# Quantising the last feed-forward's weights early, and a combination stage that only gathers

**Profiler page.** How to read it: one execution, slowest core, us unless ns; L and a number is a source line. 1 busy time by engine, 2 the same in 40 slices (tenths; PEclk the granted TensorE clock), 3 DMA queues, 4 the chain that set the end, 5 groups by cost and what they waited for, 6 DMA issues and landing times. The chain is left out here.

```text
span 2231.4 us, 27149 instructions
## 1 busy us (share of the span) xinstructions
PE 1653.2 (74%) x8480; PEld 954.2 (43%) x8502; DVE 1758.9 (79%) x2275; ACT 1143.2 (51%) x1765; POOL 1337.3 (60%) x648
## 2 busy tenths in 40 slices
PE   5666757656538548999799998999989991005998
PEld 1222213222217435676466654666556660003554
DVE  3999999999965836998589867888578885856886
ACT  4675766766633014443444445555455550734776
POOL 0779788779953003888088844888368884652111
PEclk7888888989976569999999998999989996557999
DMA  6346546447552820000000432444424227650000
GB/s 218 117 162 202 183 154 231 145 158 248 179 196 76 160 68 11 10 10 15 33 11 1 149 135 97 157 166 156 161 102 156 86 72 289 190 159 2 23 25 29
DMA packets 127144, 264.63 MB, mean 119 GB/s; under 512 B 44546, under 2 KB 48386, under 8 KB 121794
## 3 DMA queue, kind: packets, MB, share of 16 engines
q1 hardware_dynamic: 93890, 184.24, 24.7%
q0 software_dynamic: 11520, 37.76, 5.8%
q10 hardware_dynamic: 21600, 40.90, 4.9%
HBM read 180.41 MB, written 82.44 MB: 118 GB/s over the span
## 5 line engine op out<-in xcount | busy, mean ns | idle before, releaser
L470 POOL TENSOR_TENSOR ssm_hs<-ssm_hs,ssm_Cs 128x1024 f32<-128x1024 f32 x128 | 314.7, 2458 | 146.5 <-DVE ssm_hs L433 142.5
L470 POOL TENSOR_TENSOR moe_hs<-moe_hs,moe_Cs 128x1024 f32<-128x1024 f32 x128 | 301.4, 2355 | 98.5 <-DVE moe_hs L433 97.5
L433 DVE TENSOR_TENSOR_SCAN moe_hs<-moe_dA,moe_bu 128x1024 f32<-128x1024 f32 x128 | 292.6, 2286 | 20.0 <-ACT moe_dA L347 10.1
L433 DVE TENSOR_TENSOR_SCAN ssm_hs<-ssm_dA,ssm_bu 128x1024 f32<-128x1024 f32 x128 | 292.7, 2287 | 17.3 <-ACT ssm_dA L347 0.5
L460 POOL TENSOR_TENSOR moe_U<-moe_U,moe_hs 128x1024 f32<-128x1024 f32 x128 | 302.0, 2360 | 6.0
L280 PE MATMUL ssm_pY<-ssm_hs,ssm_ident 128*128 128x512 f32 x512 | 276.9, 668 | 2.8 <-POOL ssm_hs L470 2.8
L1195 PE MATMUL moe_pgu<-moe_xsh,all_Wreg 128*128 128x256 f16 x1408 | 255.3, 279 | 12.8 <-DVE moe_hsl L1440 11.3
L1245 PE MATMUL moe_pgu<-all_Wreg,moe_xth 128*128 x1280 | 243.6, 313 | 0.0
L258 PE MATMUL ssm_pB<-ssm_bc,ssm_sel 96*128 96x512 bf16 x128 | 54.7, 427 | 204.9 <-DVE ssm_bu L424 204.6
L1195 PE MATMUL moe_pgu<-moe_xsl,all_Wreg 128*128 128x256 f16 x704 | 196.9, 280 | 0.0
L665 POOL TENSOR_TENSOR ssm_wlo<-ssm_wst,ssm_whi 128x1360 f16<-128x1360 f32 x64 | 186.5, 2914 | 0.0
(11 more groups left out here) (238 smaller groups left out, 3457.7 us busy)
## 6 DMA issues: line engine op xcount, KB each, us to landing
ssm_wst<-in_w_all SPq DMA_DIRECT2D x64, 680.0 KB, 4.9
w_hi<-ssm_whi SPq DMA_DIRECT2D x64, 340.0 KB, 2.3
w_lo<-ssm_wlo SPq DMA_DIRECT2D x64, 340.0 KB, 3.1
y_d<-moe_yo ACTq DMA_DIRECT2D x80, 256.0 KB
all_Wreg<-w_hi SPq DMA_DIRECT2D x16, 1088.0 KB
all_Wreg<-w_lo SPq DMA_DIRECT2D x16, 1088.0 KB
ssm_Cs<-c_d SPq DMA_DIRECT2D x64, 256.0 KB, 5.6
gate_Y<-y_ssm ACTq DMA_DIRECT2D x8, 1024.0 KB, 9.2
```

The lines of the kernel that those rows point to most:

```text
L433: self.nc.vector.tensor_tensor_scan(self.hs[:, j, :, :].rearrange("p k t -> p (k t)"), self.dA[:, q, :, :].rearrange("p k t -> p (k t)"), ...
L470: self.nc.gpsimd.tensor_tensor(self.hs[:, j, :, :], self.hs[:, j, :, :], self.Cs[:, i:i + 1, :].to_broadcast([P, HC, L]), ALU.mult)\
```

**Old kernel.**

| what | value |
|---|---|
| median of 3 runs | 2232.67 us (2230.44 to 2234.99) |
| profiled execution | 2233.23 us, span 2231.4 us |
| busy, share of the span | PE 74%, DVE 79%, ACT 51%, POOL 60% |
| gate of layer 0 | about 654 to 726 us of the span |
| routing | about 728 to 788 us |
| combination | about 1860 to 1979 us |

**Reference program.**

```python
def _quant_weight(w):
    scale = jnp.mean(jnp.abs(w)) + EPS
    wq = jnp.clip(jnp.round(w / scale), -1.0, 1.0)
    return (wq, scale)
...
def _L1_ffn_ref(x, w_gate, w_up, w_down):          # w_gate, w_up: 2048 x 512, w_down: 512 x 2048, f32
    gate = jax.nn.silu(_qlinear(x, w_gate))
    up = _qlinear(x, w_up)
    return _qlinear(gate * up, w_down)
...
x = x + _L0_xattn_ref(ctx_1024, _layernorm(x, axis=-1), ...)
x = x + _L0_ffn_ref(_layernorm(x, axis=-1), ...)     # 16 experts, top 4, and the shared expert
x = x + _L1_xattn_ref(ctx_1024, _layernorm(x, axis=-1), ...)
x = x + _L1_ffn_ref(_layernorm(x, axis=-1), ...)
return x
```

**Modification.** The three matrices are quantised earlier by a new class: w_gate and w_up beside the gate of layer 0, w_down beside the routing. ScalarE sums the magnitudes (Abs with an accumulator), scales and rounds; GpSimd clips; the bf16 result is stored to DRAM. The combination loads it from there with three DMAs, has no arithmetic on weights any more, and gathers into 16 places instead of 8.

```diff
+class Ternary:
+    def __init__(self, nc, m, d, r, mats):
+        self.nc, self.r, self.mats = nc, r, mats
+        self.src = [d["w_gate"].rearrange("(k p) n -> p k n", p=P), d["w_up"].rearrange("(k p) n -> p k n", p=P),
+                    d["w_down"].rearrange("(g k p) n -> p g k n", k=4, p=P)]
+        self.W = m.sb("tw", [P, len(mats), 4, IF])
+        self.q = m.sb("tq", [P, 2, IF], BF16)
+        self.rest = m.sb("trest", [P, 2, IF], BF16)
+        self.sum = m.sb("tsum", [P, len(mats), 4])
+        self.tot = m.sb("ttot", [P, len(mats)])
+        self.inv = m.sb("tinv", [P, len(mats)])
+        self.rnd = m.sb("trnd", [P, 2])
+        self.pa = m.ps("tpa", [P, 4])
+        self.w_in = [m.sem(f"tw_in{i}") for i in range(4 * len(mats))]
+        self.rnd_rdy = m.sem("trnd_rdy")
+        self.abs_rdy = m.sem("tabs_rdy")
+        self.tot_rdy = m.sem("ttot_rdy")
+        self.all_rdy = m.sem("tall_rdy")
+        self.sc_rdy = m.sem("tsc_rdy")
+        self.up_rdy = m.sem("tup_rdy")
+        self.clip_rdy = m.sem("tclip_rdy")
+        self.q_rdy = m.sem("tq_rdy")
+        self.q_out = [m.sem(f"tq_out{i}") for i in range(2)]
+    def act_load(self, act, z, k):
+        w = self.W[:, z, k, :]
+        if self.mats[z] == 2:
+            w = w.rearrange("p (k n) -> p k n", k=4)
+        act.dma_start(w, self.src[self.mats[z]][:, k]).then_inc(self.w_in[4 * z + k], 16)
+    def act_abs(self, act, z, k):
+        j = 4 * z + k
+        act.wait_ge(self.w_in[j], 16)
+        if j >= 2:
+            act.wait_ge(self.abs_rdy, j - 1)
+        self.nc.scalar.activation(self.rest[:, j % 2, :], self.W[:, z, k, :], ACT.Abs,
+                                  accum_out=self.sum[:, z, k:k + 1]).then_inc(self.abs_rdy, 1)
+    def act_up(self, act, z, k):
+        if k == 0:
+            act.wait_ge(self.rnd_rdy, 2)
+            act.wait_ge(self.sc_rdy, 2 * z + 2)
+        w = self.W[:, z, k, :]
+        self.nc.scalar.activation(w, w, ACT.Identity, bias=self.rnd[:, 0:1],
+                                  scale=self.inv[:, z:z + 1]).then_inc(self.up_rdy, 1)
+    def act_out(self, act, z, k):
+        j = 4 * z + k
+        act.wait_ge(self.clip_rdy, j + 1)
+        if j >= 2:
+            act.wait_ge(self.q_out[j % 2], 16 * (j // 2))
+        self.nc.scalar.activation(self.q[:, j % 2, :], self.W[:, z, k, :], ACT.Identity,
+                                  bias=self.rnd[:, 1:2]).then_inc(self.q_rdy, 1)
+    def store(self, eng, z, k):
+        j = 4 * z + k
+        eng.wait_ge(self.q_rdy, j + 1)
+        eng.dma_start(self.r["wq_d"][self.mats[z]][:, k, :], self.q[:, j % 2, :]).then_inc(self.q_out[j % 2], 16)
+    def stored(self, eng):
+        for j in range(2):
+            eng.wait_ge(self.q_out[j], 16 * 2 * len(self.mats))
+    def pool_clip(self, pool, z, k):
+        w = self.W[:, z, k, :]
+        pool.wait_ge(self.up_rdy, 4 * z + k + 1)
+        self.nc.gpsimd.tensor_scalar(w, w, ROUND + 1.0, ROUND - 1.0, ALU.min, ALU.max).then_inc(self.clip_rdy, 1)
+    def dve_start(self, dve):
+        self.nc.vector.memset(self.rnd[:, 0:1], ROUND).then_inc(self.rnd_rdy, 1)
+        self.nc.vector.memset(self.rnd[:, 1:2], -ROUND).then_inc(self.rnd_rdy, 1)
+    def dve_total(self, dve, z):
+        dve.wait_ge(self.abs_rdy, 4 * (z + 1))
+        self.nc.vector.reduce_sum(self.tot[:, z:z + 1], self.sum[:, z, :], AX.X).then_inc(self.tot_rdy, 1)
+    def pe_total(self, pe, z, ones):
+        pe.wait_ge(self.tot_rdy, z + 1)
+        self.nc.tensor.matmul(self.pa[:, z:z + 1], ones, self.tot[:, z:z + 1], start=True, stop=True).then_inc(self.all_rdy, 1)
+    def dve_scale(self, dve, z):
+        V, wsc = self.nc.vector, self.r["wsc"][:, self.mats[z]:self.mats[z] + 1]
+        dve.wait_ge(self.all_rdy, z + 1)
+        V.tensor_scalar(wsc, self.pa[:, z:z + 1], 1.0 / (H * IF), EPS, ALU.mult, ALU.add).then_inc(self.sc_rdy, 1)
+        dve.wait_ge(self.sc_rdy, 2 * z + 1)
+        V.reciprocal(self.inv[:, z:z + 1], wsc).then_inc(self.sc_rdy, 1)
...
+        if l == 0:
+            ones = m.sb("ones", [P, P])
+            Q = Ternary(nc, m, d, r, (0, 1))
...
                 sp.dma_start(ident[:], d["ident"]).then_inc(loaded, 16)
                 if l == 0:
                     sp.dma_start(wr[:], d["w_router"].rearrange("(k p) n -> p k n", p=P)).then_inc(loaded, 16)
+                    sp.dma_start(ones[:], d["ones"]).then_inc(loaded, 16)
                     for i in range(TT):
                         sp.wait_ge(xn_rdy, i + 1)
                         sp.dma_start(r["xn_d"][i * P:(i + 1) * P, :], xn[:, i % 4, :]).then_inc(xn_out[i % 4], 16)
                     for q in range(4):
                         sp.wait_ge(xn_out[q], 16 * TT // 4)
-            NLOAD = 32 if l == 0 else 16
+            NLOAD = 48 if l == 0 else 16
             @block.vector
             def _(dve):
                 nc.vector.memset(eps[:], EPS).then_inc(eps_rdy, 1)
+                if l == 0:
+                    Q.dve_start(dve)
                 for i in range(TT):
                     nc.vector.bn_stats(st[:, 0, i, :], X[:, i, :]).then_inc(st_rdy, 1)
                 for i in range(TT):
...
                 for b in range(B):
                     if l == 0:
                         layernorm(b)
+                        if b in (0, 2):
+                            Q.dve_total(dve, b // 2)
+                            Q.dve_scale(dve, b // 2)
                     if b + 2 < B:
                         add(b + 2)
...
                 for b in range(B):
                     own = slice(b * KC, (b + 1) * KC)
                     act.dma_start(Y[:, own, :], y_ssm.rearrange("(i p) t -> p i t", p=P)[:, own, :]).then_inc(y_in[b], 16)
+                if l == 0:
+                    for j in range(8):
+                        Q.act_load(act, j // 4, j % 4)
                 act.wait_ge(eps_rdy, 1)
                 act.wait_ge(mv_rdy, TT)
                 nc.scalar.activation(sd[:, 0, :], mv[:, :, 1], ACT.Sqrt, bias=eps[:]).then_inc(sd_rdy, 1)
...
                         if i >= 4:
                             act.wait_ge(lg_rdy, i - 3)
                         nc.scalar.copy(xT[:, i % 4, :, :], pn[i % 2][:]).then_inc(xT_rdy, 1)
+                        if b == 0:
+                            Q.act_up(act, 0, c)
+                        if b == 1:
+                            Q.act_out(act, 0, c)
+                            Q.act_abs(act, 1, c)
+                            Q.store(act, 0, c)
+                        if b == 2:
+                            Q.act_up(act, 1, c)
+                        if b == 3:
+                            Q.act_out(act, 1, c)
+                            if c:
+                                Q.store(act, 1, c - 1)
                 if l == 0:
+                    Q.act_abs(act, 0, 0)
+                    Q.act_abs(act, 0, 1)
                     second(0)
+                    Q.act_abs(act, 0, 2)
                     second(1)
+                    Q.act_abs(act, 0, 3)
                     for b in range(B):
                         evac(b)
                         if b + 2 < B:
                             second(b + 2)
                     act.wait_ge(lg_rdy, TT)
                     nc.scalar.copy(r["logit"][:], plog[:, :, 0:E + 1]).then_inc(lg_out, 1)
+                    Q.store(act, 1, 3)
+                    Q.stored(act)
             @block.gpsimd
             def _(pool):
...
                     pool.wait_ge(y_in[i // KC], 16)
                     pool.wait_ge(g_rdy, i + 1)
                     nc.gpsimd.tensor_tensor(Y[:, i, :], Y[:, i, :], G[:, i, :], ALU.mult).then_inc(yg_rdy, 1)
+                for j in range(8 if l == 0 else 0):
+                    Q.pool_clip(pool, j // 4, j % 4)
             @block.tensor
             def _(pe):
...
                     if b + 2 < B:
                         y_transpose(b + 2)
                     if l == 0:
+                        if b in (0, 2):
+                            Q.pe_total(pe, b // 2, ones[:])
                         router(b)
         m.clear()
...
+        Q = Ternary(nc, m, d, r, (2,))
...
             @block.scalar
             def _(act):
+                for k in range(4):
+                    Q.act_load(act, 0, k)
                 act.wait_ge(mx_rdy, 1)
                 nc.scalar.activation(ex[:], ex[:], ACT.Exp).then_inc(e_rdy, 1)
                 nc.scalar.activation(r["sig"][:], r["logit"][:, :, E], ACT.Sigmoid).then_inc(fin, 1)
+                for k in range(4):
+                    Q.act_abs(act, 0, k)
+                for k in range(4):
+                    Q.act_up(act, 0, k)
+                for k in range(4):
+                    Q.act_out(act, 0, k)
+                    Q.store(act, 0, k)
+                Q.stored(act)
+
+            @block.gpsimd
+            def _(pool):
+                for k in range(4):
+                    Q.pool_clip(pool, 0, k)
             @block.vector
             def _(dve):
...
                 V = nc.vector
```

(37 more changed lines are left out.)

**Predicted.** Stages separated by barriers pass gains and losses on undiminished, and ScalarE was taken to bound the gate of layer 0. Combination -25, gate +28 and routing +3 gave +6 us: 2238 us, range 2223 to 2251, slower at 0.57.

**Outcome.** New time over old: 1.0068, so slower.

The changed kernel took 2249.82 us (median of 4 runs, 2247.92 to 2253.28), beside 2233.83 us for the kernel before (2230.44 to 2235.17). The ratio is 1.0068, 95% interval [1.0054, 1.0082]: 16 us slower. Its profiled span is 2246.6 us, beside 2231.4.

What follows compares the result with a forecast made beforehand.

Steps and rivals of the forecast that it cites:

- Combination, -25: Combination: arithmetic goes, 64 gathers at 1.41 us each plus 4.5 us tail end at about 1954 instead of 1978.8, 25 us saved.
- Gate, +28: Gate of layer 0: 20 ScalarE passes, 40 us, between copies TensorE awaits; stretch of 35.9 us becomes about 64, 28 lost.
- The 4 us for issuing stores: Gate of layer 0: some 4 us for issuing stores, an estimated term of the stretch of about 64 us.
- the four sums ahead of the first copy, put at nothing: Gate of layer 0: four of ScalarE's 24 passes fit into its idle time before the first copy.
- "w_down's passes fit beside VectorE's chain", about +3: Routing: w_down's passes fit beside VectorE's chain; the delayed small tables, total and scale lose about 3 us.
- The delay of the small tables, part of those 3: Routing: w_down's transfer delays the small tables, part of about 3 us lost.
- The total and the scale in the chain: Routing: w_down's total and scale stand in VectorE's chain, part of about 3 us lost.
- The faster gathers at 1.25 us each: Rival in combination: gathers every 1.25 us give 34; with hand-overs hidden, gate takes 20; about 2220 us; faster, chance 0.23.

**Why the prediction had the direction right and the loss too small.**

The main cause of the 16 us: ScalarE's quantising passes, put between the copies that TensorE waits for in the gate of layer 0, make up, with all that hangs on them, 22.7 of the 26.5 us by which that stage grew, and so the gate took back all of the 26.4 us that the combination gave. With those passes and their clips left out, and the loads and stores kept, the kernel took 2226.01 us instead of 2249.82. The routing then lost 12.8 us more, with nothing to pay for it. Against 2233.83 us before, the changed combination alone, with no quantisation anywhere, took 2207.74.

The forecast was 2238 us (2223 to 2251), slower, with a sum of -25 in the combination, +28 in the gate and +3 in the routing. The time lies in the range, at its upper end, and some luck is in that. Gate and combination cancel to 0.1 us, so what made the kernel slower by more than the 2.3 us of the other stages is the routing. There the forecast had 3 us where 12.8 were lost, and the width of the range covered it.

- **Combination, -25: right.** It was reckoned from the pace of the gathers while VectorE only adds, 1.41 us each, and the stage's tail. Measured: 1.40 us on average, 1.43 at the end, and 26.4 us off the stage. With 8 places instead of 16 the stage was 5.8 us longer, so the rest, 20.6, came from the arithmetic that left VectorE and from the smaller loads, which no run separates.
- **Gate, +28: right in its mechanism and nearly in its size.** Scaling and rounding measured 2.1 and 2.0 us each, as in the combination, the sums 1.9 and 0.2 for reading the accumulator. The stage grew by 26.5 us. ScalarE had stood idle for about 21 us ahead of its copies, and still did for 11.7: work put in program order between the two halves of a hand-over filled the idle engine only as far as the other engine worked meanwhile. Two of the smaller terms were off and partly cancel. The 4 us for issuing stores do not show as idle time of ScalarE, which waited 0.2 us for a store, and the four sums ahead of the first copy, put at nothing, came with a first copy 2.1 us later.
- **"w_down's passes fit beside VectorE's chain", about +3: this step failed.** The routing grew by 12.8 us. ScalarE's passes did fit, but two other things did not. GpSimd's clips hold VectorE: four instructions of 0.3 us took 1.9 to 2.0 each, until the clip beside them ended, 6.4 us in all. With the clips left out the routing was 6.1 us shorter and the kernel took 2244.24 us. The forecast named no price for the clips at all, though the diff put them on an engine beside VectorE's chain.
- **The delay of the small tables, part of those 3: too small.** The four 1 MB loads, issued ahead of the tables, brought the first VectorE instruction from 4.1 to 9.8 us behind the stage's start. With the loads issued behind the tables it stood at 4.0 us again, but ScalarE's exponential, behind the issue of the loads and a table load, then came 2.6 us late, so that the stage was shorter by 3.2 us only, and the time (2249.32 us) did not change by more than its interval.
- **The total and the scale in the chain: small, as forecast.** They lengthened VectorE's loop by 0.3 us. Of the 12.8 us, 5.7 lie ahead of the first VectorE instruction and 6.4 in the held ones.
- **The faster gathers at 1.25 us each, which would have made the change a gain: they came only at the start.** Up to 1923.39 us, while VectorE had made few adds, the gathers of the changed kernel are 1.27 us apart on average, and 1.45 from there on. The forecast's one pace is about the mean of the two.

The Trainium skill, "SBUF — State Buffer", section "SBUF: two separate sides", says of the pair of ports that VectorE and GpSimd share that it "is an exclusive lock, not a bandwidth split": of a GpSimd instruction and a VectorE instruction that runs in a two-port mode or has two inputs in SBUF (against one that reads SBUF), whichever starts first keeps the pair for its whole instruction. The trace agrees where the clip started first: a 0.31 us instruction that began 0.07 us behind its clip lasted 1.88 us, to the clip's end. The first of the four is recorded 0.04 us ahead of its clip and was held all the same, so for that one the records do not show who came first. In which mode the held instructions ran, no row shows. The Trainium skill, "DMA: Bandwidth & Descriptors", section "Queues, rings and completion order", says that each DMA engine goes round between the queues it has work for; that would delay small tables behind bulk loads of another queue. The 9.8 us agree with it, but no run here shows the order of single packets.

What stays open: profiled executions differ in the experts' stage, whose code is the same in all, from 1070.0 to 1077.7 us. So differences of a few us in the whole time are read from the lengths of the stages, not from one time.

**What to carry to other kernels.**

Work that moves to an "idle" engine should be priced by the order it gets there: if it stands between a hand-over and the next, add it in full and take off only the waits that it fills: here 41.3 us of passes filled about 15. When an operation moves to GpSimd, look at which VectorE instructions run at that time: four clips of 1.9 us cost a critical VectorE chain 6.4 us here, so nearly their full length is the first estimate. And a bulk load issued at a stage's start can be paid by the small loads that the first instruction waits for, here with 5.7 us.

**What the runs showed of the hardware.**

- Each GpSimd clip of 128x2048 f32 (about 1.9 us) held one VectorE instruction of 128x80, from 0.31 to between 1.88 and 1.98 us. In the gate, VectorE's 128x512 normalising passes between 690 and 728 us went from a mean of 0.54 us to 0.81, as clips ran beside some of them. They did not set the stage's end there: the slowed tiles were ready 4.3 us before TensorE took them.
- Twelve stores of 512 KB, issued by ScalarE right behind four 1 MB loads, kept its queue of instructions for 11.46 us and delayed its arithmetic by 4.3 us. In the changed kernel the eight loads behind the same four took until 664.5 us, and the engine's first work began at 664.72, 10.9 us behind the stage's start as before: nothing was delayed.
- The granted clock of TensorE differs between executions at the same place of the same code. Some 48 us into the experts' stage, eight f32 matmuls took 3.69 us in the kernel before, at a granted clock of 1.00 (2.4 GHz), and 6.68 us in the run with the loads behind the tables, at 0.54 (mostly 1.2 GHz). In both, TensorE had stood idle for 3.86 us just before. Before:

```profile
837.95 3.69 PE L236 MATMUL moe_bu<-moe_U,moe_w_x 128*112 128x512 f32 x8 [3.86 <-ACT moe_U L307]
```

and with the loads behind the tables:

```profile
874.36 6.68 PE L236 MATMUL moe_bu<-moe_U,moe_w_x 128*112 128x512 f32 x8 [3.86 <-ACT moe_U L307]
```

These 3.0 us are part of the 7.6 by which the two stages differ. Of what made the clock differ there, no run tells.
